# Values by full rows, small inputs first, and each result stored one unit later

## The chip, the cores and the metric

The kernel runs on one core of one Trainium2 chip. The metric is the device time of one execution in microseconds (us): the median of three runs, 4440.2 us for the kernel before (4437.23 to 4440.41).

## The reference

A recommendation model over 2048 samples. Each sample has 39 features of 64 numbers: 13 dense inputs times an embedding row, and 26 rows gathered from tables of 1250 rows each. The sum of three branches goes through a sigmoid:

```python
dense_part = dense_input[:, :, None] * dense_embed[None]
sparse_part = sparse_embed[jnp.arange(26)[None, :], sparse_input]
all_input = jnp.concatenate([dense_part, sparse_part], axis=1).reshape(b, -1)   # (2048, 2496)
linear_out = all_input @ lin_w.T + lin_b
dnn_out = _dnn(all_input, ...)        # 2496 -> 1024 -> 512 -> 256, relu, then -> 1
att = all_input.reshape(b, 39, 64)
for i in range(3):
    q = att @ wq[i].T; v = att @ wv[i].T          # 8 heads of 8 numbers
    scores = q @ q.T / sqrt(8)                    # 39 x 39 for each sample and head
    att = relu(softmax(scores) @ v + att @ wr[i].T)
att_out = _dnn(att.reshape(b, -1), ...)           # a second network of the same sizes
return sigmoid(linear_out + dnn_out + att_out)
```

All tensors are float32.

## The kernel before

**Stages.** `build_kernel` runs `dnn_stage` ("dnn"), `attention_stage`, `dnn_stage` ("att") and `finish_stage`. The first stage gathers the rows, writes them to the DRAM tensor `x_rows`, and computes the linear and the first dense branch in 8 batches of 256 samples. The attention stage reads `x_rows` and writes `att_rows`, which the third stage reads.

**The opening of the first stage** (the block at lines 461 to 523). SP loads five small inputs, each counted by 16 on `small_in`: the indices, `table_base`, the dense inputs, `lin_w` and the identity `ident` (lines 464 to 468). It then loads the embedding, waits for `zeros_ready`, writes zeros to the rows of `x_rows` behind the 2048 samples (line 476), and stores the first gathered rows. ScalarE issues all weights (`load_weights`, lines 210 to 216: eight pieces of 1280 KB, then 2048, 512 and 1 KB), splits two weight pieces into a high and a low part (line 333), waits for the zeros to be stored, since they share a tile with what it writes next, and splits the turned rows. VectorE sets that tile to zero (line 500), waits for all five small inputs (`small_in` at 80), turns the indices into row numbers in some short steps from line 503, copies the row numbers for the gathers (line 248), makes the dense rows (line 252) and the row numbers for the gathers ahead (line 245), and computes the low parts. GpSimd waits for the row numbers and issues 52 gathers of 128 rows (line 225) for the first batch, then 13 for the next one. TensorE turns the gathered rows as they come (line 298). Each block ends when all engines have finished their part, and only then can the loop body (matmuls at line 378) begin.

**Units of the attention stage.** A unit is one layer of 24 samples (8 groups of 3 samples, so that 3 x 39 = 117 partitions are in use). Six streams of 24 samples go round in turn, three layers each: 18 units are a step, 15 steps are 270 units. For each unit TensorE does the following. It projects q and the residual r of unit u+2 (`pe_project`, line 696). Where the unit three ahead is of layer 0, it turns its freshly loaded input (`pe_turn`, line 688), which ScalarE copies (`act_take`, line 713). It computes the values of unit u+1 (`pe_values`, line 705). And it does the scores, the shift and the mix of unit u, in banks. A bank holds three of the unit's 16 products of one group and one half of the heads: `scores` (line 929, three matmuls), a maximum by VectorE (line 988), a diagonal of the negative maxima by GpSimd (`m_diag`, line 1035), `shift` (line 937, which adds that diagonal to the bank in PSUM), an exponential by ScalarE (line 1054), and the mix with the values (line 957, 32-column products). A unit has 5 1/3 banks, three units have 16. The order of all this on each engine is fixed by functions from unit to bank (`project_at`, `turn_at`, `values_at`, `add_at`, `mixed_at`). In fp32 a matmul leaves two weight loads and two matmul records in the trace, which are called passes here.

**Values.** The input tile `x` of a unit holds four groups on partitions 0 to 63 and four on 64 to 127. `pe_values` multiplies each half by `wv` of 64 rows and 64 columns: eight matmuls, the lower half into bank A of `psP`, the upper into bank B. ScalarE's `spread` copies both banks three times, once for each sample of a group, to `v_sb`.

**SP's loop** (lines 889 to 911). SP issues every transfer between SBUF and DRAM in this stage, in program order, on one queue. In its iteration u these are: write_o, the mixed result of unit u-2 (line 676) after `turned_back`; write_q, the projections of unit u+2 (line 660) after `qr_copied`; where the unit is in layer 0, the load of its stream's next input xt (line 646); for a unit u-3 of layer 2, a wait for `out_ready` and the store of its result (line 653) from one of two tiles `x_out`; read_o (line 682), a wait for the residual add of the unit before (`res_added`) and for write_o to have landed, then the read into the single tile `o_dense`; and read_q (lines 667 and 671), seven transfers. VectorE's add (line 750) waits for read_o, and its relu (line 756) writes either the next layer's input or `x_out`; with the third result and later it waits until the tile's last store has landed (`stored`). VectorE sets `out_ready` behind the relu.

Of the kernel before, what the change touches and what calls it, by code (L numbers as in the profile page):

```python
# [29 lines left out]
F32 = mybir.dt.float32  # L30
# [6 lines left out]
P = 128  # L37
E = 64
H = 8
D = 8  # L40
HALVES = 2
QUADS = 4
LAYERS = 3
# [74 lines left out]
def dnn_stage(nc, sem, a, pre, rows_dram, first_row, total, ident, clear, lin_sum):  # L118
# [21 lines left out]
    with ExitStack() as ctx:  # L140
# [319 lines left out]
        if gathers:  # L460
            with nc.Block() as block:
                @block.sync
                def _(sp):
                    sp.dma_start(idx_in, a["sparse"].rearrange("(t p) n -> p t n", p=P)).then_inc(small_in, 16)
                    sp.dma_start(base[:], a["table_base"].partition_broadcast(P)).then_inc(small_in, 16)
                    sp.dma_start(dense[:], a["dense"].rearrange("(t p) n -> p t n", p=P)).then_inc(small_in, 16)
                    sp.dma_start(lin_w[:], a["lin_w"]).then_inc(small_in, 16)
                    sp.dma_start(ident[:], a["ident"]).then_inc(small_in, 16)
                    sp.wait_ge(idx_step, 2)
                    load_embed(sp)  # L470
                    sp.wait_ge(zeros_ready, 1)
                    pieces = range(B, rows_dram.shape[0], P)
                    zeros = xT[:, HI].rearrange("p c n -> p (c n)").bitcast(F32)
                    for row in pieces:
                        count = min(P, rows_dram.shape[0] - row)
                        sp.dma_start(rows_dram[row:row + count, :], zeros[0:count, 0:K0]).then_inc(zeros_stored, 16)
                    store_rows(sp, 0)

                @block.gpsimd
                def _(pool):  # L480
                    gather(pool, 0)
                    gather_next(pool)

                @block.tensor
                def _(pe):
                    for pair in range(KH):
                        turn_rows(pe, 0, pair)

                @block.scalar
                def _(act):  # L490
                    load_weights(act)
                    for i in range(2):
                        high_piece(act, i)
                    act.wait_ge(zeros_stored, 16 * (-(-(rows_dram.shape[0] - B) // P)))
                    for pair in range(KH):
                        high_rows(act, pair)

                @block.vector
                def _(dve):
                    nc.vector.memset(xT[:, HI].bitcast(F32), 0.0).then_inc(zeros_ready, 1)  # L500
                    nc.vector.memset(ones[:], 1.0).then_inc(idx_step, 1)
                    dve.wait_ge(small_in, 80)
                    nc.vector.tensor_copy(idx_f, idx_in).then_inc(idx_step, 1)
                    dve.wait_ge(idx_step, 2)

                    nc.vector.tensor_scalar(wrap, idx_f, 0.0, float(ROWS), ALU.is_lt, ALU.mult).then_inc(idx_step, 1)
                    dve.wait_ge(idx_step, 3)
                    nc.vector.tensor_tensor(idx_f, idx_f, wrap, ALU.add).then_inc(idx_step, 1)
                    dve.wait_ge(idx_step, 4)
                    nc.vector.tensor_scalar(wrap, idx_f, 0.0, float(ROWS - 1), ALU.max, ALU.min) \  # L510
                      .then_inc(idx_step, 1)
                    dve.wait_ge(idx_step, 5)
                    nc.vector.tensor_tensor(rows[:, 0:TILES, :], wrap, base[:].unsqueeze(1).to_broadcast([P, TILES, NS]),
                                            ALU.add).then_inc(idx_step, 1)
                    nc.vector.tensor_copy(rows[:, TILES, :], base[:]).then_inc(idx_step, 1)
                    dve.wait_ge(idx_step, 7)
                    dense_rows(dve, 0)
                    next_rows(1)
                    for i in range(2):
                        dve.wait_ge(w_hi, i + 1)  # L520
                        low_piece(i)
                    for pair in range(KH):
                        low_rows(dve, pair)
        else:
            with nc.Block() as block:
                @block.sync
                def _(sp):
                    load_rows(sp, 0)
                    load_weights(sp)

                @block.scalar
                def _(act):
                    for i in range(2):
                        high_piece(act, i)
                    for pair in range(KH):
                        high_rows(act, pair)

                @block.tensor
                def _(pe):
                    for pair in range(KH):  # L540
                        turn_rows(pe, 0, pair)

                @block.vector
                def _(dve):
                    for i in range(2):
                        dve.wait_ge(w_hi, i + 1)
                        low_piece(i)
                    for pair in range(KH):
                        low_rows(dve, pair)
# [7 lines left out]
def attention_stage(nc, sem, a, x_dram, att_dram, ident, clear, F, K0, STEPS):  # L557
# [19 lines left out]
    with ExitStack() as ctx:  # L577
# [1 line left out]
        psum = lambda name, shape: ctx.enter_context(nc.psum_tensor(name, shape, F32))  # L579

        wqr = sb("wqr", [P, LAYERS, P])
        wv = sb("wv", [P, LAYERS, E])
        is_sample = sb("is_sample", [P, PACK])
        minus_diag = sb("minus_diag", [P, F])
        ones_raw = sb("ones_raw", [P, P])
# [114 lines left out]
        def pe_values(pe, ring, layer):  # L700

            for g in range(G4):
                for half in range(2):
                    rows = slice(64 * half, 64 * half + 64)
                    last = nc.tensor.matmul(psP[0:T, half, g * E:(g + 1) * E],  # L705
                                            x[ring][rows, g].rearrange("p s f -> p (s f)"),
                                            wv[rows, layer, :], start=True, stop=True)
                    if g == G4 - 1:
                        last.then_inc(v_done, 1)

        def act_take(act, ring):

# [8 lines left out]

        def spread(act, ring, k):

            dst = v_sb[:, ring].rearrange("p (b g) h c -> p b (g h) c", b=2)[:, :, :, k * D:(k + 1) * D]
            src = psP[0:T, :, 0:G4 * E].rearrange("p b (c d) -> p b c d", d=D)
            nc.scalar.activation(dst, src, ACT.Copy, scale=is_sample[0:T, k:k + 1]).then_inc(v_spread, 1)  # L726

        def blocks(t):
# [157 lines left out]
        with nc.Block() as block:  # L886
            @block.sync
            def _(sp):
                for u in range(units):

                    if 0 <= u - 2 < added:
                        sp.wait_ge(turned_back, u - 1)
                        write_o(sp, u % 2)
                    if u + 2 < units:
                        sp.wait_ge(qr_copied, 2 * (u + 1))
                        write_q(sp, stream(u + 2), (u + 2) % Q_RING)
                    k = u - 3
                    if k >= 3 and first(k) and step(k) + 1 < STEPS:
                        sp.wait_ge(x_turned, turned(k))
                        load_xt(sp, stream(k), (step(k) + 1) * STEP + stream(k) * CHUNK)  # L900
                    if u >= LAG and is_out(u - LAG):
                        sp.wait_ge(out_ready, outs(u - LAG))
                        store_out(sp, step(u - LAG) * STEP + stream(u - LAG) * CHUNK + BEHIND, outs(u - LAG - 1) % 2)
                    if 0 <= u - 2 < added:
                        if u > 2:
                            sp.wait_ge(res_added, u - 2)
                        sp.wait_ge(o_out, O_OUT * (u - 1))
                        read_o(sp, u % 2)
                    if u + 2 < units:
                        sp.wait_ge(q_out, Q_OUT * (u + 1))  # L910
                        read_q(sp, (u + 2) % Q_RING, u % 2)
                for k in range(2):
                    sp.wait_ge(stored[k], STORE * len(range(k, outs(added - 1), 2)))
                sp.wait_ge(o_out, O_OUT * added)
# [5 lines left out]
            def _(pe):  # L920
# [20 lines left out]
                for b in range(0, banks, 2):  # L941
# [8 lines left out]
                    for k in range(max(mixes_due(b), 0), max(mixes_due(b + 2), 0)):  # L950
# [5 lines left out]
                        for q in range(QUADS):  # L956
                            last = nc.tensor.matmul(  # L957
                                psO[32 * q:32 * q + 32, hf, g * F:(g + 1) * F],
                                v_sb[:, u % V_RING, g, hf * QUADS + q, :],
                                e_sb[:, k // HALF % E_RING, k % HALF * QUADS + q, :], start=True, stop=True)  # L960
                        last.then_inc(mix_done, 1)
                    u = at(b, project_at)
# [161 lines left out]
def lay_out(inputs):  # L1124
# [24 lines left out]

    wq, wv, wr = (g[name].transpose(2, 0, 1) for name in ("att_wq", "att_wv", "att_wr"))  # L1150
    a["att_wqr"] = np.concatenate([np.concatenate([wq, wr], axis=2)] * 2).reshape(P, -1)
    a["att_wv"] = np.concatenate([wv, wv]).reshape(P, -1)
    a.update(constants(F))
    return {k: c(v) for k, v in a.items()}

# [14 lines left out]
```

## Time and profile before

| | |
|---|---|
| median of 3 runs | 4440.2 us |
| profiled execution | 4465.75 us, span 4463.6 us |
| TensorE busy | 4074.8 us (91%) |
| VectorE busy | 2774.0 us (62%) |
| ScalarE busy | 2084.1 us (47%) |
| GpSimd busy | 2338.1 us (52%) |
| mean granted clock of TensorE | 0.978 |
| opening, first loop, attention loop, third and last stage begin at | 0, 130.8, 895, 3716 us |

The span is the profiled execution from the first instruction to the last; some 2 us lie around it. PE is TensorE's matmuls and PEld its weight loads, which can overlap them; DVE is VectorE, ACT ScalarE, POOL GpSimd, SP SyncE, and a q behind an engine's name is its queue, which issues transfers. Busy times overlap between engines, so they tell who works most, not who is waited for.

### The profile page before, as it was taken

To read this page: it belongs to the slowest core of one execution; us is meant where nothing else is said; L and a number is where in the kernel's file an instruction comes from. 1 tells how busy PE (TensorE), PEld (TensorE's weight loads), DVE (VectorE), ACT (ScalarE), POOL (GpSimd) and SP (SyncE) were. 2 spreads that over 40 slices of the span, in tenths; PEclk is the share of its full clock that TensorE was granted. 3 is DMA by queue.
4 is the path that set the end of the run, shared out by engine and by line. 5 is a ranking of instruction groups with operands and counts; after the bars stand their busy time and mean duration, and the time that the engine had idled before them with its cause. 6 is when DMAs were issued, how large, how long until landed. Compare 5 with 4: busy or idle time off the path is not lost. (4 is left out here: it accounts for less than half of the span.)

```text
span 4463.6 us, 142161 instructions
## 1 busy us (share of the span) xinstructions
PE 4074.8 (91%) x60031; PEld 3487.5 (78%) x60031; DVE 2774.0 (62%) x3887; ACT 2084.1 (47%) x3553; POOL 2338.1 (52%) x2143
## 2 busy tenths in 40 slices
PE   0799998799999999999999999999999996999998
PEld 0788888677777777777777777777777776988998
DVE  1455554467777777777777777777777774333332
ACT  0333333255555555555555555555555553333332
POOL 4777776066656666566666656656566561000000
PEclk9999999899999999999999999999999998999999
DMA  5222222156666666667666676666666655001000
GB/s 194 52 49 56 45 58 44 40 126 140 152 145 147 154 144 149 148 146 153 141 152 145 147 154 139 154 139 151 150 144 153 140 141 196 23 23 46 23 23 1
DMA packets 928564, 505.22 MB, mean 113 GB/s; under 512 B 703860, under 2 KB 876868, under 8 KB 921460
## 3 DMA queue, kind: packets, MB, share of 16 engines
q1 hardware_dynamic: 910980, 470.03, 44.4%
q0 software_dynamic: 13728, 14.08, 2.3%
q10 hardware_dynamic: 3296, 13.12, 0.8%
q8 instruction: 415, 6.80, 0.6%
q14 instruction: 145, 1.19, 0.1%
HBM read 301.44 MB, written 195.53 MB: 111 GB/s over the span
## 5 line engine op out<-in xcount | busy, mean ns | idle before, releaser
L1035 POOL TENSOR_TENSOR m_diag<-m,minus_diag 117x468 fp32r<-117x468 f32 x1440 | 1531.2, 1068 | 1071.2 <-DVE m L988 1060.3
L929 PE MATMUL psS<-q_heads,q_bd 128*117 128x156 f32 x8640 | 1481.5, 306 | 24.3 <-PEq L91 14.9
L929 PEld LDWEIGHTS psS<-q_heads,q_bd 128*117 128x117 f32 x8640 | 1252.0, 181 | 260.7 <-issue 200.5
L988 DVE TENSOR_REDUCE m<-psS 117x12 f32<-117x468 f32 x1440 | 899.7, 630 | 569.9 <-PE psS L929 543.2
L1054 ACT ACTIVATE e_sb<-psS 117x468 f32<-117x468 f32 x1438 | 786.8, 563 | 594.0 <-PE psS L937 580.9
L937 PE MATMUL psS<-m_diag,ones_block 117*117 117x468 f32 x1438 | 695.7, 484 | 102.2 <-POOL m_diag L1035 93.1
L726 ACT ACTIVATE v_sb<-psP,is_sample 117x512 f32<-117x512 f32 x810 | 497.9, 685 | 242.0 <-PE psP L705 242.0
L225 POOL DMA_INDIRECT dnn_x<-in_table,dnn_rows_now x325 | 452.8, 1393 | 185.4 <-issue 96.6
L957 PEld LDWEIGHTS psO<-e_sb,v_sb 117*32 117x32 f32 x34432 | 408.1, 110 | 181.1 <-issue 176.0
L378 PE MATMUL dnn_ps<-dnn_xT,dnn_w_part 128*128 128x256 f32 (+1 forms) x3840 | 498.8, 291 | 54.2 <-PEq L91 54.2
L378 PEld LDWEIGHTS dnn_ps<-dnn_xT,dnn_w_part 128*128 128x128 f32 (+1 forms) x3840 | 481.4, 197 | 71.1 <-issue 55.0
L378 PE MATMUL att_ps<-att_xT,att_w_part 128*128 128x256 f32 (+1 forms) x3840 | 494.9, 290 | 24.8 <-PEq L91 24.8
L378 PEld LDWEIGHTS att_ps<-att_xT,att_w_part 128*128 128x128 f32 (+1 forms) x3840 | 477.3, 195 | 41.7 <-issue 25.6
L957 PE MATMUL psO<-e_sb,v_sb 117*32 117x39 f32 x34432 | 496.0, 206 | 1.9 <-issue 1.3
L750 DVE TENSOR_TENSOR mixed<-o_dense,qr 64x936 f32<-64x936 f32 x267 | 361.8, 1355 | 153.0 <-DMA o_dense<-o_rows 146.8
L718 ACT ACTIVATE qr<-psP 128x468 f32<-128x468 f32 x540 | 275.5, 563 | 382.0 <-PE psP L696 373.3
L336 DVE TENSOR_TENSOR att_w_part<-att_w_sb,att_w_part 128x1280 fp32r<-128x1280 f32 x128 | 191.0, 1493 | 361.6 <-ACT att_w_part L333 361.6
L937 PEld LDWEIGHTS psS<-m_diag,ones_block 117*117 117x117 f32 x1438 | 259.7, 181 | 149.2 <-POOL m_diag L1035 147.9
L333 ACT ACTIVATE dnn_w_part<-dnn_w_sb 128x1280 fp32r<-128x1280 f32 x128 | 163.0, 1274 | 382.6 <-PE dnn_ps L378 382.6
L333 ACT ACTIVATE att_w_part<-att_w_sb 128x1280 fp32r<-128x1280 f32 x128 | 162.9, 1274 | 367.6 <-PE att_ps L378 349.3
L705 PE MATMUL psP<-wv,x 64*117 64x64 f32 x4320 | 281.4, 270 | 22.7 <-ACT x L713 21.6
L696 PE MATMUL psP<-x,wqr 64*128 64x468 f32 x1080 | 287.7, 610 | 2.3 <-DMA minus_diag<-in_minus_diag 1.2
(68 smaller groups left out, 3213.7 us busy)
## 6 DMA issues: line engine op xcount, KB each, us to landing
q_heads<-q_rows SPq DMA_DIRECT2D x1080, 78.0 KB
o_rows<-o_back SPq DMA_DIRECT2D x267, 312.0 KB, 2.8
q_rows<-qr SPq DMA_DIRECT2D x540, 117.0 KB, 2.6
q_bd<-q_rows SPq DMA_DIRECT2D x810, 78.0 KB
o_dense<-o_rows SPq DMA_DIRECT2D x534, 117.0 KB
xt<-x_rows SPq DMA_DIRECT2D x180, 117.0 KB
att_rows<-x_out SPq DMA_DIRECT2D x174, 117.0 KB
x_rows<-dnn_x SPq DMA_DIRECT2D x16, 1248.0 KB, 4.6
```

What stands on the lines that cost most here:

```text
L225: nc.gpsimd.indirect_dma_start(out=x[:, q, (ND + n) * E:(ND + n + 1) * E], out_offset=None, in_=a["table"], in_offset=bass.IndirectOffsetO ...
L333: nc.scalar.activation(w_part[:, i % 2, HI], raw_piece(i), ACT.Copy).then_inc(w_hi, 1)
L378: last = nc.tensor.matmul(ps[:, t % 4, :], w_part[0:k, i % 2, wp, c - j * KH, :], xT[0:k, xp, c, :], start=(c == 0 and m == 0), stop=(c == ...
L696: nc.tensor.matmul(psP[:, half, 0:XN], wqr[rows, layer, :], x[ring][rows].rearrange("p g s f -> p (g s f)"), start=True, stop=True) \
L726: nc.scalar.activation(dst, src, ACT.Copy, scale=is_sample[0:T, k:k + 1]).then_inc(v_spread, 1)
L750: nc.vector.tensor_tensor(flat(mixed), o_dense[E:P].rearrange("p s x -> p (s x)"), flat(qr[s]), ALU.add) \
L929: last = nc.tensor.matmul(psS[0:T, b % RING, j * HC:(j + 1) * HC], q_bd[u % Q_RING][:, hf, g].rearrange("p s f -> p (s f)"), q_heads[u % Q ...
L937: nc.tensor.matmul(psS[0:T, b % RING, 0:HALF * HC], ones_block[0:T, 0:T], m_diag[:, b % RING].rearrange("p h f -> p (h f)"), start=False, ...
L957: last = nc.tensor.matmul(psO[32 * q:32 * q + 32, hf, g * F:(g + 1) * F], v_sb[:, u % V_RING, g, hf * QUADS + q, :], e_sb[:, k // HALF % E ...
L988: nc.vector.tensor_reduce(m[:, b % RING, :], psS[0:T, b % RING, 0:HALF * HC].rearrange("p (h f) -> p h f", h=HEADS), AX_X, ALU.max).then_i ...
L1035: nc.gpsimd.tensor_tensor(m_diag[:, b % RING], m[:, b % RING, :].unsqueeze(2).to_broadcast([T, HEADS, F]), minus_diag[0:T, :].unsqueeze(1) ...
L1054: nc.scalar.activation(e_sb[:, k % E_RING].rearrange("p h f -> p (h f)"), psS[0:T, k % RING, 0:HALF * HC], ACT.Exp, scale=SCALE) \
```

## The change

ScalarE waits for the five small inputs before it loads weights; VectorE's memset for the zeros moves behind the dense rows and `next_rows`. `pe_values` becomes four matmuls over all 128 rows, with a `wv` of 128 rows and 128 columns that holds the layer's weights twice on its diagonal and zeros elsewhere; all its results lie in bank A, in another order of groups, which the mix follows. SP stores the result of unit u-4 in its iteration u, ahead of the load of xt, instead of that of unit u-3 behind it; the last result is stored behind the loop.

```diff
                 @block.scalar
                 def _(act):
+                    act.wait_ge(small_in, 80)
                     load_weights(act)
...
                 @block.vector
                 def _(dve):
-                    nc.vector.memset(xT[:, HI].bitcast(F32), 0.0).then_inc(zeros_ready, 1)
                     nc.vector.memset(ones[:], 1.0).then_inc(idx_step, 1)
                     dve.wait_ge(small_in, 80)
...
                     dense_rows(dve, 0)
                     next_rows(1)
+                    nc.vector.memset(xT[:, HI].bitcast(F32), 0.0).then_inc(zeros_ready, 1)
...
-        wv = sb("wv", [P, LAYERS, E])
+        wv = sb("wv", [P, LAYERS, P])
...
         def pe_values(pe, ring, layer):
             for g in range(G4):
-                for half in range(2):
-                    rows = slice(64 * half, 64 * half + 64)
-                    last = nc.tensor.matmul(psP[0:T, half, g * E:(g + 1) * E],
-                                            x[ring][rows, g].rearrange("p s f -> p (s f)"),
-                                            wv[rows, layer, :], start=True, stop=True)
-                    if g == G4 - 1:
-                        last.then_inc(v_done, 1)
+                last = nc.tensor.matmul(psP[0:T, A, g * P:(g + 1) * P], x[ring][:, g].rearrange("p s f -> p (s f)"),
+                                        wv[:, layer, :], start=True, stop=True)
+            last.then_inc(v_done, 2)
...
-            dst = v_sb[:, ring].rearrange("p (b g) h c -> p b (g h) c", b=2)[:, :, :, k * D:(k + 1) * D]
-            src = psP[0:T, :, 0:G4 * E].rearrange("p b (c d) -> p b c d", d=D)
+            dst = v_sb[:, ring].rearrange("p n h c -> p (n h) c")[:, :, k * D:(k + 1) * D]
+            src = psP[0:T, A, 0:GROUPS * E].rearrange("p (c d) -> p c d", d=D)
...
                         write_q(sp, stream(u + 2), (u + 2) % Q_RING)
+                    k = u - LAG - 1
+                    if k >= 0 and is_out(k):
+                        sp.wait_ge(out_ready, outs(k))
+                        store_out(sp, step(k) * STEP + stream(k) * CHUNK + BEHIND, outs(k - 1) % 2)
                     k = u - 3
                     if k >= 3 and first(k) and step(k) + 1 < STEPS:
                         sp.wait_ge(x_turned, turned(k))
                         load_xt(sp, stream(k), (step(k) + 1) * STEP + stream(k) * CHUNK)
-                    if u >= LAG and is_out(u - LAG):
-                        sp.wait_ge(out_ready, outs(u - LAG))
-                        store_out(sp, step(u - LAG) * STEP + stream(u - LAG) * CHUNK + BEHIND, outs(u - LAG - 1) % 2)
...
+                k = units - LAG - 1
+                sp.wait_ge(out_ready, outs(k))
+                store_out(sp, step(k) * STEP + stream(k) * CHUNK + BEHIND, outs(k - 1) % 2)
                 for k in range(2):
                     sp.wait_ge(stored[k], STORE * len(range(k, outs(added - 1), 2)))
...
-                                v_sb[:, u % V_RING, g, hf * QUADS + q, :],
+                                v_sb[:, u % V_RING, g % G4 * 2 + g // G4, hf * QUADS + q, :],
...
-    a["att_wv"] = np.concatenate([wv, wv]).reshape(P, -1)
+    none = np.zeros_like(wv)
+    a["att_wv"] = np.concatenate([np.concatenate([wv, none], axis=2), np.concatenate([none, wv], axis=2)]).reshape(P, -1)
```

## Rows read from the trace of the kernel before

**Rows 1.** Stretches: us; busy us (and count) of PE, PEld, DVE, ACT, POOL; clock, DMA share, GB/s
```profile
895.00:3715.70 2820.70, 2685.65 (x50228) 2187.48 (x50227) 2106.74 (x3042) 1572.55 (x2868) 1778.66 (x1705) 0.99 0.65 146
...
10.00:15.00 5.00, 0.00 (x0) 0.00 (x0) 0.00 (x0) 0.00 (x0) 0.00 (x0) 1.00 1.01 418
```

**Rows 2.** Stretches of 16 banks, instructions on `m_diag`: PE, PEld, POOL; clock, DMA share, GB/s
```profile
1957.85:1987.82 29.97, 7.69 (x17) 2.86 (x16) 17.59 (x17) 1.00 0.56 137
1987.82:2020.80 32.98, 7.67 (x17) 2.86 (x16) 16.60 (x17) 1.00 0.68 138
2020.80:2054.68 33.88, 7.69 (x17) 2.86 (x16) 15.72 (x17) 1.00 0.71 144
```

**Rows 3.** In order of time: start us, us, engine; a turn and the values behind it
```profile
2027.20 0.62 PE L688 MATMUL psP<-ident,xt 117*128 117x117 f32 x4
...
2028.56 0.32 PE L705 MATMUL psP<-wv,x 64*117 64x64 f32 x2 [0.74 <-ACT x L713]
```

**Rows 4.** Who waited for whom: us in total, times, longest us
```profile
DVE mixed L750 <- DMA o_dense<-o_rows: 146.8, 86, 4.9
...
PE psS L937 <- POOL m_diag L1035: 93.1, 111, 2.1
...
SPq L886 <- DMA att_rows<-x_out: 4.3, 1, 4.3
```

**Rows 5.** In order of time, the opening
```profile
1.89 4.33 DVE L500 MEMSET dnn_xT<- 128x5120 f32 x1 [1.89 <-issue]
...
15.56 18.65 SPq L467 DMA_DIRECT2D dnn_lin_w<-in_lin_w  x1
...
38.96 0.38 DVE L503 CAST dnn_h<-dnn_h 128x416 f32<-128x416 int32 x1 [32.74 <-DMA ident<-in_ident]
...
42.01 1.12 POOL L225 DMA_INDIRECT dnn_x<-in_table,dnn_rows_now  x1 [41.55 <-DVE dnn_rows_now L248]
...
123.16 0.94 POOL L225 DMA_INDIRECT dnn_x<-in_table,dnn_rows_next  x1 [0.30 <-issue]
...
130.80 19.38 PE L378 MATMUL dnn_ps<-dnn_xT,dnn_w_part 128*128 128x256 f32 x141 [16.95 <-PEq L91]
```

**Rows 6.** Transfers of the first 60 us: KB each, median us to landing
```profile
dnn_h<-in_sparse SPq DMA_DIRECT2D x1, 208.0 KB, 29.5
...
ident<-in_ident SPq DMA_DIRECT2D x1, 64.0 KB, 4.7
```

**Rows 7.** In order of time, values and the scores behind them, from overlapping cuts
```profile
2005.74 1.03 PE L705 MATMUL psP<-wv,x 64*117 64x64 f32 x16
...
2006.71 1.05 PE L929 MATMUL psS<-q_heads,q_bd 128*117 128x156 f32 x6
...
2006.94 0.56 PE L929 MATMUL psS<-q_heads,q_bd 128*117 128x156 f32 x3
...
2007.33 0.43 PE L929 MATMUL psS<-q_heads,q_bd 128*117 128x156 f32 x2
```

**Rows 8.** In order of time: a clean unit, then store units
```profile
1972.00 0.55 SPq L676 DMA_DIRECT2D o_rows<-o_back  x1
...
1974.72 0.78 SPq L682 DMA_DIRECT2D o_dense<-o_rows  x2
...
1993.56 0.55 SPq L676 DMA_DIRECT2D o_rows<-o_back  x1
...
...
1996.99 1.89 SPq L682 DMA_DIRECT2D o_dense<-o_rows  x2
...
2003.50 0.55 SPq L676 DMA_DIRECT2D o_rows<-o_back  x1
...
2008.49 1.25 SPq L682 DMA_DIRECT2D o_dense<-o_rows  x2
...
2015.07 1.13 DVE L750 TENSOR_TENSOR mixed<-o_dense,qr 64x936 f32<-64x936 f32 x1 [1.57 <-DMA o_dense<-o_rows]
...
2018.06 0.47 PE L937 MATMUL psS<-m_diag,ones_block 117*117 117x468 f32 x1 [1.79 <-POOL m_diag L1035]
```

## The prediction

> **What bounds the kernel now.** I read the stretches by stage first, then stretches of equal work inside the longest stage, then the waits, and last the instructions in order of time at the three places that the change touches. In the attention loop TensorE is busy for 2685.65 of 2820.70 us, 95% [rows 1]: this stage is bound by TensorE and a little waiting. The first matmul of the first feed-forward loop starts only at 130.80 us, behind a row of gathers on GpSimd [rows 5]: the opening is bound by something else. The two feed-forward loops are not touched, and I leave them as they are.
>
> Inside the attention loop I cut stretches of 16 score banks, which is three units each. A stretch of layer 1 takes 29.97 us; the second half of layer 2 takes 32.98 and the first half of the next layer 0 takes 33.88 [rows 2]. Ninety stretches at 29.97 would be 2697 us, so 123 us are extra. Part of that is real work: in 29 half layers TensorE turns three new inputs. One of the three turns is followed by values that wait for ScalarE's copy, 1.36 us from 2027.20 to 2028.56 with 0.74 of it idle; each of the others takes up to 0.62 us [rows 3], and I count 0.4. That is 2.2 us a half and 63 us in all (75 at most), and leaves 48 to 60 us of stalls. The waits say of which kind: VectorE's add waited 86 times, 146.8 us in all, for `o_dense`, and TensorE's shift 111 times, 93.1 us, for `m_diag` [rows 4]. There are 87 results to store (270 units less 3, a third of them), about as many as the add has waits: these are the units where SP stores a result ahead of its read of `o_dense`.
>
> **The opening.** SP issues the small inputs from the start, but ScalarE's queue puts 13 MB of weights beside them. The 208 KB of indices take 29.5 us to land [rows 6], SP's queue is held at line 467 from 15.56 for 18.65 us, and VectorE takes up the indices at 38.96, when `ident` has landed. The first gather starts 3.05 us later at 42.01, and GpSimd issues 65 (52, and 13 ahead), 1.25 us apart, the last at 123.16; the loop body's first matmul follows at 130.80 [rows 5]. The other engines' parts in between are short, so the block ends with GpSimd, and an earlier first gather moves all of it.
> With the weights held back, I take `small_in` as complete at 10.5 us. The lower end is 6: `ident` alone took 4.7 us to land [rows 6], and the first issue and the loads ahead of it come on top. The upper end is 16, if SP is as long about what stands ahead of line 467 as now (15.56). So the gathers start 23 to 33 us earlier, 28.5 by my value.
> The price: 13 MB of weights start 10 us later, and 4 MB of zeros are written in the same traffic. At 418 GB/s [rows 1] the 17 MB need 41 us and end near 52 us. What wants them is the body, which would start at 102, and the split of the first turned rows, whose 26 gathers end near 14 + 33 = 47 us: up to 50 us of delay are covered in the body's case, and in the other only work that is itself ahead of GpSimd's last gather (near 95) is late. VectorE's memset of 4.33 us [rows 5] was hidden ahead of the indices; now it stands behind the dense rows, where VectorE waits for ScalarE's split next. It may hold up GpSimd beside it: nothing to 4.3 us, and I take 1.5. The opening gives 28.5 − 1.5 = 27 us, range 19 to 33.
>
> **Values by full rows.** Eight products of 64 rows and 64 columns (16 passes) become four of 128 rows and 128 columns (8 passes). Now the scores start 0.97 us after the first pass of the values (2005.74 to 2006.71), and their second pass 0.23 us later (2006.94). From there on a pass takes 0.13 us (three end after 0.56 us, two after 0.43), so 0.10 us of the 0.23 is a weight load that no matmul covers [rows 7]. In the later passes 156 columns cover that load, at 0.83 ns a column. Eight passes of 128 columns are 8 × 0.107 = 0.85 us, with the first load 0.95, as long as now. But the scores then follow a matmul over the same full rows, as their later passes do, and their own first load is covered. The gain is 0.10 us in each of 267 units, 26 us, as the upper end, since a pass can't be shorter than its columns. The lower end is 0: the last pass of the values ends about 0.1 us later, ScalarE's spreads and exponentials with it, and where a shift waits for GpSimd in any case (the 111 of [rows 4], about one unit in three) a faster TensorE only waits longer. I take two thirds, 18 us. The larger `wv` (96 KB more), one bank read instead of two at the same 512 elements, and the order of the groups in `v_sb` change addresses, not amounts of work behind which anything waits: nothing.
> The page "TensorE: Matmul & The Clock Gate" of the Trainium skill says, in "Part 3: Packing small matmuls — row/col tiling", that a weight load overlaps matmuls in flight only when the row group differs. By that rule the full-row passes would run load and stream one after the other, which is the second rival below. The trace disagrees: full-row scores start 0.13 us apart [rows 7].
>
> **The store one unit behind.** A unit of SP's loop is now write_o, write_q, (load of xt), wait for the result, store, read_o, read_q. In a clean unit write_o goes out at 1972.00 and read_o at 1974.72, 2.7 us behind; behind write_q it waits for write_o's data to land. In the store unit that begins at 2003.50, SP sits until VectorE's relu is over, and read_o goes out at 2008.49, 5.0 us behind. VectorE's add starts at 2015.07 after 1.57 us of idleness, with reduces queued behind it, and TensorE's shift waits 1.79 us for `m_diag` at 2018.06. In the first store unit of a row the relu was long over: write_o at 1993.56, store, read_o at 1996.99, 3.4 us behind, and SP begins the next unit 9.9 us after this one [rows 8].
> The change makes all six store units like that first one, since a result of a unit ago is ready. The read of 2008.49 would go out at 2003.50 + 3.4 = 2006.9, 1.6 us earlier: the 1.57 us wait of the add is just gone, and with it the 1.79 us at the shift. SP's unit of 9.9 us fits into the 10.0 to 11.3 us that TensorE takes for one (a third of 29.97 and 33.88). What is late next: read_o is still 0.7 us behind a clean unit, its data land behind 234 KB of result, and the sixth store now falls into a unit that also loads xt. I put a sixth of the 54 us (the middle of 48 to 60) there and take 45. Bounds: 0, if the traffic and not the wait makes the data late; 60, all stalls.
> Queued behind the moved store are the load of xt, read_o and read_q, later by some 0.7 us against no store at all (3.4 against 2.7), because most of the store's issue falls into the wait that is there. VectorE's relu must find the older tile stored. SP waited 4.3 us for the last store at the end of the stage [rows 4]; issued by 3.3 us into a unit, a store lands near 7.6. The relu that wants this tile stands behind the add that comes 11.6 us into the unit now (2003.50 to 2015.07 [rows 8]) and 10 us then: free. The store behind the loop waits for the relu that its forerunner waited for: nothing.
>
> **The sum.** 27 + 18 + 45 = 90 us. The profiled execution took 4465.75 us, 2.15 more than its span of 4463.6 and 25.5 above the median of 4440.2; I take the difference off the median and get 4350 us.
>
> **The rivals.**
> *The store gives little* (24%). The data are late because they land behind each other, and moving the store only reorders the queue. For it: the add of 2015.07 comes 6.6 us after its read was issued, most of that in the queue. Against: the idleness stands where SP waited. With 10 instead of 45: 27 + 18 + 10 = 55, 4385 us.
> *Slower: the weight loads of full rows are not hidden* (4%). Eight passes would cost 0.10 + 0.107 each, 1.65 us against 0.97; 0.68 × 267 = 182 us more, less 27 and 45 of the other parts, is 4550 us. It decides from (27 + 45) / 267 = 0.27 us a unit on. Against it stands the 0.13 us between the scores' passes, the same kind of pass. This is the time that the rule of the page above would give.
> *The opening is given back* (8%). The gathers now run while weights and zeros fill the queues; at half speed over 40 us, 20 of the 27 us go: 4370 us. Against: each gather is 32 KB, and GpSimd only issues it.
> *The forecast* has 64%, with 4325 to 4375 for itself.
>
> **The range.** All low ends together (19 + 0 + 0) leave 4421, all high ones (33 + 26 + 60) 4321. The low ends are independent and unlikely to meet; two of them with a middle one leave about 4402. So 4320 to 4402. A measurement of this kernel can tell 0.2%, 9 us. Faster by more: 0.95; within it: 0.01; slower: 0.04, the second rival.
>
> **What would show it.** Opening: first gather near 14 us, last near 95, first body matmul near 103; wrong if the first gather comes after 20 or they stand more than 1.3 us apart. Values: eight records a unit, the scores 0.95 us after the first and their second pass 0.13 behind; wrong if it is 0.23 again. Store: read_o 3.2 to 3.5 us behind write_o in all six units, the add's waits for `o_dense` well under 146.8 us, and stretches near 32 us in place of 32.98 and 33.88, clean ones near 29.75. The forecast falls if the attention loop takes more than 2780 us.

## The result, and the profile after

The changed kernel takes 4408.5 us (median of 4 runs, 4405.5 to 4418.5) against 4440.3: ratio 0.9932, 95% interval 0.9915 to 0.995. By the medians it is 32 us faster; the ratio goes by the means and gives 30. 4350 was forecast, and 4408.5 lies above the range. The profiled executions differ by 47 us (spans 4463.6 and 4416.4), because the one of before is 25 us above its own median and the one of after 10 above its own; that matters below.

The opening after, in order of time, answers to [rows 5]:

```profile
7.12 0.38 DVE L503 CAST dnn_h<-dnn_h 128x416 f32<-128x416 int32 x1 [6.24 <-DMA ident<-in_ident]
...
10.18 1.12 POOL L225 DMA_INDIRECT dnn_x<-in_table,dnn_rows_now  x1 [9.72 <-DVE dnn_rows_now L248]
...
18.04 4.33 DVE L519 MEMSET dnn_xT<- 128x5120 f32 x1 [1.00 <-issue]
18.39 0.94 POOL L225 DMA_INDIRECT dnn_x<-in_table,dnn_rows_now  x1 [0.30 <-issue]
19.64 0.94 POOL L225 DMA_INDIRECT dnn_x<-in_table,dnn_rows_now  x1 [0.30 <-issue]
...
99.34 0.98 PE L378 MATMUL dnn_ps<-dnn_xT,dnn_w_part 128*128 128x256 f32 x3 [16.96 <-PEq L91]
```

The small inputs are in at 7.1 us, the first gather starts at 10.18, and the body's first matmul at 99.34 instead of 130.80: 31.5 us. That is as much as the whole gain, which is a coincidence, as the experiments show: the other two parts nearly cancel. The memset does not disturb the gathers beside it, which stay 1.25 us apart.

The values after, and the scores behind them, from overlapping cuts, answer to [rows 7]:

```profile
1968.82 1.13 PE L704 MATMUL psP<-wv,x 128*117 128x128 f32 x8
...
1969.79 0.56 PE L930 MATMUL psS<-q_heads,q_bd 128*117 128x156 f32 x3
```

The scores start 0.97 us after the values, as before, and their first three passes take 0.56 us, which before only the second to fourth did: the uncovered load is gone.

Stretches of 16 banks in the attention loop, the instructions on `m_diag`, answer to [rows 2], with the granted clock, the DMA share and GB/s at the end. They are the two halves of one layer 0, a clean stretch, and the second half of layer 2:

```profile
1982.01:2015.21 33.20, 7.68 (x17) 2.86 (x16) 15.73 (x17) 1.00 0.72 147
2015.21:2051.31 36.10, 8.29 (x17) 3.14 (x16) 15.72 (x17) 0.91 0.74 149
2051.31:2081.01 29.70, 7.69 (x17) 2.86 (x16) 17.59 (x17) 1.00 0.65 158
...
2140.43:2171.51 31.08, 7.68 (x17) 2.86 (x16) 17.59 (x17) 1.00 0.66 148
```

Clean stretches fell from 29.97 to 29.70, the second half of layer 2 from 32.98 to 31.08. But the second half of layer 0 takes 36.1 us, and only there is the mean clock 0.91. This is where the sixth store and a load of xt stand in one iteration of SP. The waits, against [rows 4]:

```profile
DVE mixed L747 <- DMA o_dense<-o_rows: 131.0, 63, 4.8
...
PE psS L938 <- POOL m_diag L1036: 78.9, 112, 2.1
...
PE psS L930 <- DMA q_heads<-q_rows: 29.5, 18, 3.2
```

The waits for `o_dense` are fewer but hardly less in sum, and a wait that I had not read at all, TensorE's for `q_heads`, stands at 29.5 us. In the trace of before it was

```profile
PE psS L929 <- DMA q_heads<-q_rows: 8.1, 9, 2.2
```

The iteration of SP with store and load, in order of time:

```profile
2022.12 0.55 SPq L677 DMA_DIRECT2D o_rows<-o_back  x1
2022.71 1.09 SPq L661 DMA_DIRECT2D q_rows<-qr  x2
...
2023.84 1.37 SPq L654 DMA_DIRECT2D att_rows<-x_out  x2
...
2025.26 1.64 SPq L647 DMA_DIRECT2D xt<-x_rows  x2
2027.00 1.33 SPq L683 DMA_DIRECT2D o_dense<-o_rows  x2
2028.38 1.98 SPq L668 DMA_DIRECT2D q_bd<-q_rows  x3
2030.40 2.33 SPq L672 DMA_DIRECT2D q_heads<-q_rows  x4
...
2033.74 1.13 DVE L747 TENSOR_TENSOR mixed<-o_dense,qr 64x936 f32<-64x936 f32 x1 [4.25 <-DMA o_dense<-o_rows]
...
2036.79 0.87 PE L930 MATMUL psS<-q_heads,q_bd 128*117 128x156 f32 x2 [3.18 <-DMA q_heads<-q_rows]
```

read_o goes out 4.9 us behind write_o, as late as in the worst unit of before, and read_q (lines 668 and 672) ends 10.6 us behind it. The add waits 4.25 us, and then the scores of the next unit but one wait 3.18 us for their q. What follows is worse; stretches of time, with the granted clock as third number from the end:

```profile
2033.50:2036.79 3.29, 0.11 (x2) 0.00 (x1) 3.01 (x4) 1.46 (x3) 1.06 (x1) 0.90 0.99 254
2036.79:2038.00 1.21, 1.21 (x4) 1.14 (x5) 1.18 (x3) 0.00 (x0) 0.30 (x1) 0.50 0.84 195
2038.00:2040.00 2.00, 2.00 (x12) 1.54 (x14) 1.78 (x4) 0.56 (x1) 1.69 (x3) 0.50 0.53 134
2040.00:2042.00 2.00, 2.00 (x66) 1.55 (x68) 0.29 (x1) 0.56 (x1) 1.87 (x2) 0.50 0.84 138
...
2227.30:2230.70 3.40, 3.40 (x69) 1.70 (x69) 1.08 (x3) 0.56 (x1) 2.88 (x3) 0.50 0.77 157
2415.00:2418.40 3.40, 3.40 (x72) 2.63 (x72) 2.18 (x4) 1.00 (x2) 3.09 (x4) 0.50 0.74 160
```

After the wait of 3.18 us TensorE has its lower level, 1.2 of 2.4 GHz, for over 5 us. The last two rows are the same place one and two steps later, shortly behind waits for `q_heads` of 2.18 and 1.97 us. So a wait here can cost its own length and then the slower matmuls behind it. The Trainium skill ("TensorE: Matmul & The Clock Gate", "Why this matters for your kernels") warns of idle gaps beyond some 3 us between bursts of matmuls. The rows agree with the warning but not with the figure: the waits of 2.18 and 1.97 us were followed by the lower level too.

### The profile page after: what moved, and what is told of

Read it like the earlier page. It is cut to its first block and busy times, and to the rows that moved or that the text cites. A ratio compares the mean times of both kernels' runs of the same rounds, so it can differ in the third digit from the quotient of the medians.

```text
span 4416.4 us, 137841 instructions
## 1 busy us (share of the span) xinstructions
PE 4054.8 (92%) x57871; PEld 3482.3 (79%) x57871; DVE 2771.7 (63%) x3887; ACT 2081.8 (47%) x3553; POOL 2341.4 (53%) x2143
## 5 line engine op out<-in xcount | busy, mean ns | idle before, releaser
L930 PE MATMUL psS<-q_heads,q_bd 128*117 128x156 f32 x8640 | 1455.1, 303 | 44.1 <-DMA q_heads<-q_rows 29.5
L704 PE MATMUL psP<-wv,x 128*117 128x128 f32 x2160 | 307.2, 286 | 22.7 <-ACT x L710 21.6
L336 DVE TENSOR_TENSOR dnn_w_part<-dnn_w_sb,dnn_w_part 128x1280 fp32r<-128x1280 f32 x128 | 191.0, 1493 | 173.9 <-ACT dnn_w_part L333 173.9
```

The lines of the kernel that those rows point to most:

```text
L336: nc.vector.tensor_tensor(w_part[:, i % 2, LO], raw_piece(i), w_part[:, i % 2, HI].bitcast(F32), ALU.subtract).then_inc(w_ready, 1)
L930: last = nc.tensor.matmul(psS[0:T, b % RING, j * HC:(j + 1) * HC], q_bd[u % Q_RING][:, hf, g].rearrange("p s f -> p (s f)"), q_heads[u % Q ...
```

## The experiments

All ratios are to the kernel before, run beside them on the same chip. us are the ratio's distance from 1 times that kernel's median there: 4438.6 on the chip of `e1` to `e4`, 4419.7 on that of `e5` to `e8`, 4433.7 on that of `e9` to `e12` and 4433.2 on that of `e13` to `e15`. One and the same kernel can have other stalls on another chip (the waits for `o_dense` are 92.7 us in `e6` and 127.5 in `e11`), so traces are compared, where it can be done, on one chip. The time of a layer is that of its 32 banks, the median of the steps; in the changed kernel it is 67.6, 59.4 and 60.7 us for layers 0, 1 and 2.

**Each part alone.** `e1_opening` has only the first hunks of the diff, `e2_values` only `wv`, `pe_values`, `spread`, the mix's index and the host's `att_wv`, `e3_store` only SP's loop.

> The kernel before with the opening's edits alone (weights behind the small inputs, memset behind the dense rows). Theory A (the opening is worth its whole shift, 31.5 us by the two traces, and the other two edits together nothing): the first body matmul at 99 us instead of 130.8 and the median 29 to 33 us under that of before (ratio 0.9925 to 0.9935). Theory B (part of the 31.5 us comes back later in the same stage, so the attention stage must have gained something): median only 10 to 22 us lower.

Measured 0.9927 (0.9914 to 0.994): 32 us faster. Theory A.

> The kernel before with the values by full rows alone. Theory A (the uncovered weight load of 0.10 us goes in every unit and nothing takes it back): clean stretches of 16 banks take 29.70 instead of 29.97 us, 90 of them 24 to 27 us, median 20 to 27 us lower (ratio 0.994 to 0.9955). Theory B (faster values only lengthen TensorE's waits for GpSimd or for SP's transfers): median 0 to 10 us lower, clean stretches still 29.70, store stretches longer than before by the difference.

Measured 0.9965 (0.9953 to 0.9977): 15.5 us faster (10 to 21). Between the two: clean stretches take 29.69 us, so their whole gain is there. They are three of a step's six, 45 in all, and at 0.28 us each they make up 12.6 us of the 15.5. The other 45, with stores, turns or loads, keep little of the same gain.

> The kernel before with the store's move alone. Theory A (five of the six stores gain, the sixth, which now shares an iteration with a load of xt, delays read_o and read_q and costs more than the five gain): layer 2 about 1.8 us shorter a step, layer 0 about 2 us longer, median 0 to 15 us SLOWER, TensorE's waits for q_heads over 25 us in all instead of 8. Theory B (the sixth store is harmless, and the waits for q_heads come from the faster values): median 15 to 30 us faster, waits for q_heads near 8 us.

Measured 1.0067 (1.0054 to 1.008): 30 us *slower*, twice what Theory A expected at most. Its waits:

```profile
DVE mixed L750 <- DMA o_dense<-o_rows: 122.7, 55, 4.3
...
PE psS L941 <- POOL m_diag L1039: 66.8, 103, 2.5
...
PE psS L933 <- DMA q_heads<-q_rows: 35.3, 20, 3.3
```

and those of `e1_opening`, whose attention stage is that of before:

```profile
PE psS L938 <- POOL m_diag L1036: 81.6, 109, 1.6
...
PE psS L930 <- DMA q_heads<-q_rows: 4.8, 7, 2.7
```

So the waits for `q_heads` come from the store's move, not from the values, and TensorE waits 16 us more for the two together (102.1 against 86.4). The other half of the loss is longer busy time at a lower clock. The attention loop of `e3_store`, then of `e1_opening` (us, and behind the comma TensorE's busy us, for the same instructions):

```profile
895.00:3716.40 2821.40, 2686.62 (x50214) 2187.96 (x50213) 2110.65 (x3042) 1570.64 (x2867) 1781.90 (x1705) 0.99 0.65 146
```
```profile
863.00:3652.40 2789.40, 2671.89 (x50228) 2179.70 (x50227) 2107.05 (x3043) 1572.18 (x2868) 1775.95 (x1705) 1.00 0.65 147
```

The loops differ by 32 us, of which 15 are longer busy time. The second row shows more: the unchanged attention loop takes 2789 us in this execution and 2821 in the one I predicted from [rows 1]. 14 of these 31 us are longer busy time (2685.65 against 2671.89).

**The place of the load.** Number the 18 iterations of a step from 0. The changed kernel stores in iterations 16, 17, 0, 1, 2 and 3 and loads in 3 to 8, so the two meet in iteration 3, 13 times in the kernel. Before the change the stores stood in 15, 16, 17, 0, 1 and 2 and met no load. In the changed kernel, the load of xt was moved:

```diff
 e4_load_behind_read_q: the four lines of the load stand behind read_q, at the end of the iteration
 e6, e11, e15_load_one_later:
-                    k = u - 3      # the load; the store is unchanged
+                    k = u - 4
 e13_two_meetings:                  k = u - 2
 e14_load_four_later:               k = u - 7
```

> The changed kernel with the load of xt moved behind read_q in every iteration of SP's loop; all else the same. Theory A (the cost sits in the one iteration with store and load ahead of the reads): read_o in that iteration goes out 3.3 us behind write_o instead of 4.9, TensorE's waits for q_heads fall from 29.5 to under 12 us, layer 0 from 67.6 to 64 to 65.5 us, and the median falls 25 to 45 us below that of the changed kernel (4365 to 4385 if that is 4408). Theory B (the late reads come from the traffic of store and load, wherever they stand in the queue): layer 0 stays within 0.7 us of 67.6, median within 10 us of the changed kernel.

Measured 0.9917 (0.9903 to 0.9931), 7 us under the changed kernel's, with intervals that overlap: neither theory. Layer 0 fell to 63.5 us, but layer 1 rose from 59.4 to 61.2. The next write_o and write_q then stand behind the load, which is my reading of it. The waits for `q_heads` hardly fell, to 27.9 us.

> The changed kernel with the load of xt for unit u-4 instead of u-3 in SP's iteration u, so that no iteration has both a store and a load; both stay ahead of the reads. Theory A (the collision in one iteration a step is the whole cost of the store's move): layer 0 falls from 67.6 to about 63.5 us, layer 1 stays at 59.4, TensorE's waits for q_heads fall under 12 us, median 4365 to 4385. Theory B (every store that stands ahead of the reads delays read_q, collision or not, and the load only adds to it): layer 0 stays over 65.5 us, waits for q_heads over 20 us, median 4395 to 4410.

Measured 0.9864 (0.9847 to 0.988): 60 us faster than before and 30 under the changed kernel. Theory A, with 9.0 us of waits for `q_heads` and 63.0 us for layer 0; the median, on a chip where the kernel before takes 4419.7, is 4357. The same stretches as above, in the repetition `e11`:

```profile
1971.11:2002.56 31.45, 7.70 (x17) 2.87 (x16) 15.78 (x17) 1.00 0.69 144
2002.56:2036.72 34.16, 7.95 (x17) 2.96 (x16) 16.61 (x17) 0.95 0.75 160
2036.72:2066.42 29.70, 7.70 (x17) 2.87 (x16) 17.56 (x17) 1.00 0.68 159
```

and its waits:

```profile
DVE mixed L747 <- DMA o_dense<-o_rows: 127.5, 74, 4.9
...
PE psS L930 <- DMA q_heads<-q_rows: 11.7, 14, 2.1
```

The lower clock is rarer here, not gone (0.95 in the second stretch). What the meeting costs is seen best on one chip. The attention loop of the changed kernel in its repetition `e10`, then of `e11`:

```profile
862.56:3670.74 2808.18, 2667.57 (x48082) 2184.52 (x48082) 2103.76 (x3042) 1566.76 (x2868) 1776.66 (x1705) 0.99 0.65 146
```
```profile
861.31:3636.42 2775.11, 2648.88 (x48082) 2169.15 (x48082) 2096.16 (x3042) 1567.20 (x2868) 1775.17 (x1705) 1.00 0.65 148
```

The loop of `e10` is 33 us longer: 19 us of longer busy time for the same matmuls and 14 us more of idleness. Its waits for `q_heads` are 30.9 us against 11.7.

Why iteration 3? Counted from VectorE's first reduce of unit u, read_q of iteration 3 is issued on average by 19.0 us in `e10`, and by 17.3 in `e11`. With the old order (`e12`) no iteration is later than 17.5. In iterations 16 and 1 of the old order read_q ends as long behind write_o as in the meeting (11.0 and 10.9 us against 11.4), but write_o starts 3 to 4 us into the unit there, and 7.6 in iteration 3. The place that had least to spare got the longest iteration.

**What the store's move is worth without the meeting.** `e5_no_store_move` is the changed kernel with SP's loop of before.

> The changed kernel without its third part (opening and values changed, store where it was). If the parts add up as they did alone (34 and 16 to 18 us under the kernel before), the median is 4386 to 4392, 16 to 24 us under the changed kernel's 4408 (ratio to before 0.988 to 0.990). If instead the two parts share a slack, it is 4395 to 4410. Layer 0 of a step near 64.3 us instead of 67.6, layer 2 near 61.2 instead of 60.7.

Measured 0.988 (0.9866 to 0.9894): the parts add up within the intervals (53 us, and 49 in the repetition `e12`, against 32 + 15.5), and the changed kernel's third part costs it 23 us.

**Both behind the reads.** `e7` has opening and values, and store (of unit u-3) and load behind read_q; `e8` only the load there and the store as before.

> Opening and values changed, and in every iteration both the store (of unit u-3, with its wait) and the load of xt behind read_q. Theory A (what counts is that nothing stands ahead of read_o and read_q; SP has 2 to 3 us to spare once in three units): waits for o_dense under 60 us, median 4360 to 4380. Theory B (SP has no time to spare in a row of units; what stands behind read_q delays the next write_o and write_q as much): median 4385 to 4405, as with the load alone behind read_q (4402).

Measured 1.0214 (1.0199 to 1.0229): 95 us slower than before, far outside both. The waits for `o_dense` are 241.6 us, those for `q_heads` 73.6:

```profile
DVE mixed L747 <- DMA o_dense<-o_rows: 241.6, 111, 5.5
...
PE psS L926 <- DMA q_heads<-q_rows: 73.6, 63, 3.5
```

SP's waits point at the cause. In `e7`, then in `e10`, SP waited for write_o's data to land, ahead of read_o:

```profile
SPq L897 <- DMA o_rows<-o_back: 492.1, 266, 4.4
```
```profile
SPq L905 <- DMA o_rows<-o_back: 148.4, 148, 3.2
```

A store ahead of the next write_o holds up write_o's data, on which read_o waits; ahead of the reads it stood where SP waits for that landing anyway. This is read from the waits, and no run separates it from the later issue of write_o itself.

> Opening and values changed, the store where it was before the change, the load of xt behind read_q. It tells what the load's place alone does without the store's move. Theory A (load and store do not meet in the old order, so the load's place matters little): within 8 us of the kernel without the store's move. Theory B (a load behind read_q delays the next write_o): 8 to 20 us slower than that, layer 1 over 60.5 us instead of 59.4.

Measured 0.9925 (0.9912 to 0.9938), 20 us slower than `e5` on its chip: Theory B, at its upper end. Layer 1 takes 60.8 us.

**Queue or traffic.** `e9_load_by_act` is the changed kernel with the load taken out of SP's loop and issued by ScalarE's queue:

```diff
+                        k = u + 3                      # ScalarE, behind act_take
+                        if step(k) + 1 < STEPS:
+                            load_xt(act, stream(k), (step(k) + 1) * STEP + stream(k) * CHUNK)
```

> The changed kernel with the loads of xt issued by ScalarE's queue, right behind its copy of the turned input, instead of by SP. Theory A (SP's queue is the limit: what delays read_o and read_q is the issue and the order on one queue): layer 0 falls to about 63 us or less, waits for q_heads under 12 us, as with the load one iteration later, ratio to before 0.984 to 0.988. Theory B (the 16 transfer engines are the limit in that iteration, whichever queue the load is on): layer 0 stays over 65.5 us, ratio 0.991 to 0.994. ScalarE's issue of two transfers may delay an exponential: up to 1 us a load, 87 loads.

Measured 0.9951 (0.9938 to 0.9964): no better than the changed kernel (`e10`, on this chip, 0.9942). Layer 0 takes 66.6 us, as in Theory B, and the ratio lies a little above its range. But it does not decide. ScalarE's place for the loads is units 15 to 2 of a step, beside five of the six stores. So with no load on SP's queue the loss is still there, and with stores and loads side by side in five iterations it is no larger than with one on a single queue. TensorE's waits for `q_heads` were 40.2 us against 30.9. How much of a meeting's cost is the order on SP's queue, and how much the traffic, stays open.

> The changed kernel itself, on the same chip as the others of this call: ratio to before 0.992 to 0.995. Against it the cost of the meeting of load and store is read directly (30 us if the first comparison holds).

> The same kernel as e6_load_one_later, to tell it from e12 and from e10 on one chip. Ratio to before 0.985 to 0.988, so 25 to 35 us under e10. Theory A (five of six moves of the store gain something): 5 to 15 us under e12. Theory B (with the meeting gone the move is worth nothing): within 5 us of e12.

> The same kernel as e5_no_store_move (opening and values only). Ratio to before 0.987 to 0.9895; 20 to 30 us under e10.

Measured: 0.9942 (0.9926 to 0.9959), 0.9875 (0.986 to 0.9889) and 0.989 (0.9875 to 0.9904). One meeting a step costs 30 us, again. `e11` is 7 us under `e12`, as `e6` was 7 under `e5`; each pair's intervals overlap, so a gain of some 7 us from the store's move is likely and not shown. SP's waits, in `e12` and then in `e11`, point at why it is so little:

```profile
SPq L904 <- DMA o_rows<-o_back: 117.7, 121, 2.3
...
SPq L654 <- DVE x_out L753: 43.0, 38, 7.4
...
SPq L668 <- DMA q_rows<-qr: 35.7, 77, 2.5
```
```profile
SPq L905 <- DMA o_rows<-o_back: 142.8, 141, 3.0
SPq L668 <- DMA q_rows<-qr: 42.0, 87, 2.4
...
SPq L654 <- DVE x_out L753: 8.7, 12, 4.5
```

With the store a unit later SP waits 34 us less for the result, and 31 us more for the data of write_o and write_q to land.

> The changed kernel with the load of xt for unit u-2 in iteration u, one iteration earlier, so that two iterations a step have both a store and a load, instead of one. Theory A (each meeting costs about 2 us a step by delaying read_o and read_q): 15 to 35 us slower than the changed kernel, ratio to before 0.998 to 1.002; TensorE's waits for q_heads over 45 us. Theory B (only the last store's place matters, as SP has got behind by then, and a second meeting right ahead of it changes little): within 8 us of the changed kernel.

> The changed kernel with the load for unit u-7 in iteration u: all loads fall into layer 1, three iterations behind the last store. Theory A (no meeting is what counts): as with one later, ratio 0.985 to 0.988. Theory B (SP is still behind right after the last store, and a load there costs too): 5 to 15 us under the kernel with one later, ratio 0.982 to 0.985, layer 0 under 63 us in the profile.

> The same kernel as e6_load_one_later, beside e13 and e14 on their chip: ratio to before 0.985 to 0.988.

Measured: 1.0 (0.9991 to 1.001), 0.9874 (0.9859 to 0.9888), 0.9868 (0.9854 to 0.9883). With no, one and two meetings a step the ratio is 0.987, 0.993 to 0.994, 1.000: 26 to 30 us each (the kernel with one was not run on this chip; its ratio is that of the other two). Theory A, except that the waits for `q_heads` were only 21.7 us with two meetings, against 12.0 in `e15`; those for `m_diag` rose too (95.4 us against 82.3), and TensorE was busy 24.5 us longer (4055.1 against 4030.6). How far behind the stores the load stands makes no difference once they do not meet. `e6` is the fastest version, 0.7% under the changed kernel.

## Why the prediction was wrong

- **The opening: right, a little low.** 27 us forecast (19 to 33), 32 measured. The mechanism held: the first gather came at 10.18 us, where the prediction had it near 14. `small_in` was complete at 7 us and not 10.5, as SP's queue is hardly held once no weights are beside it, and the memset cost nothing.
- **Values by full rows: right.** 18 forecast (0 to 26), 15.5 measured. The covered first load is there in the clean stretches (0.28 us in three units, 0.30 forecast), and what is missing from 26 us is missing in the other stretches; the second rival (unhidden loads, 4550 us) did not happen.
- **The store one unit behind: wrong in sign.** 45 forecast (0 to 60), −23 to −30 measured. The step that failed: "the sixth store now falls into a unit that also loads xt. I put a sixth of the 54 us ... there". It costs 26 to 30 us. I weighed the sixth only by the lateness of read_o. Behind it stands read_q, and TensorE's scores wait for that; I had seen that it is queued there and not asked when it is needed. And TensorE's waits were priced at their own length, where over half of the meeting's cost (19 of 33 us) is slower matmuls.
- **The other five stores: far too much.** They were to give the 45 us, since the change "makes all six store units like that first one" and the wait of the add is "just gone". Without the meeting the move gave about 7 us. On average over some 13 steps read_o goes out 3.4, 4.8, 4.3, 3.3, 4.9 and 4.3 us behind write_o in the six store units before, and 3.7, 3.7, 3.3, 3.9, 3.8 and 4.9 after, where 3.2 to 3.5 was expected in all six. What SP no longer waits for the result, it waits for landings (34 us less, 31 more). The second half of layer 2 fell from 32.98 to 31.08 us between the two profiles, but only from 31.6 to 31.0 on average from `e12` to `e11`. As 7 − 30 = −23, the two steps account for the whole distance from 45.
- **The size of the stalls: wrong too.** "Leaves 48 to 60 us of stalls" came from one execution, 25.5 us above the median of the runs, and I took the difference off at the end as if it had nothing to do with the argument. It was made of such stalls and of the lower clock with them: by the same reckoning the loop of `e1_opening` leaves 2789 − 2697 − 63 = 29 us. Nor are the 93.1 us for `m_diag` all stalls to be had: some 0.73 us of them stand in every clean stretch, and so in the 29.97 already. The 87 results are the 90 of layer 2 less 3, and not a third of 267, which is 89; nothing rests on it. The prediction's own sign was met: the forecast was to fall if the attention loop took more than 2780 us, and it takes 2803.6.
- **The rivals.** "The store gives little" (4385) was nearest. Its 10 us, with data that are late because they land behind each other, fit the move without the meeting (7 us, and SP's waits for landings). No rival named the meeting as a loss. The bound of 0 for the store's part stood for a gain that vanishes; a new order on a full queue can also lose.

## What to carry to other kernels

When a transfer is moved on a queue that is nearly full, write down every iteration as it will be, find the one with the most in it, and ask of all that stands behind, the last above all, when its reader needs it. Beside TensorE's waits compare its busy time for the same instructions: here the lower clock cost as much as the waits, so a wait that can be avoided may be worth twice its length. If the profiled execution is slower than the median by more than the effect in question, look for the difference in the stalls before using them as the gain to be had.

## What had not been expected of the hardware

A wait's length does not tell whether the lower clock follows it. In the trace of before, a wait of 1.13 us for `m_diag` was followed within 2 us by 3.4 us at 1.2 GHz; in `e13`, a wait of 3.20 us for `q_heads` was followed by nothing of the kind. The wait and the stretch, first of before, then of `e13`:

```profile
1862.85 0.47 PE L937 MATMUL psS<-m_diag,ones_block 117*117 117x468 f32 x1 [1.13 <-POOL m_diag L1035]
...
1864.70:1868.10 3.40, 3.40 (x14) 3.25 (x13) 1.52 (x3) 2.34 (x4) 2.14 (x4) 0.50 0.71 95
```
```profile
1855.31 0.52 PE L930 MATMUL psS<-q_heads,q_bd 128*117 128x156 f32 x2 [3.20 <-DMA q_heads<-q_rows]
...
1852.10:1862.00 9.90, 6.70 (x143) 5.32 (x143) 7.71 (x12) 4.62 (x9) 5.88 (x6) 1.00 0.75 179
```

And transfers issued by another engine's queue beside SP's were not free: TensorE waited 40.2 us for `q_heads` with them there, against 30.9 on the same chip without, although SP issued less.
